# Two tables of edge sums instead of four in a graph layer on one Trainium2 core

### Which function is being tuned?

```python
def _L0_gnn_ref(x, rows, cols, edge_vals, weight1, weight2, gamma, beta):
    ...
    gathered = edge_vals[:, None] * x[cols]
    new_x = jax.ops.segment_sum(gathered, rows, num_segments=N_NODES)
    out1 = new_x @ hamilton1
    mean = jnp.mean(out1, axis=0)
    var = jnp.mean(jnp.square(out1 - mean), axis=0)
    out1 = (out1 - mean) * jax.lax.rsqrt(var + BN_EPS) * gamma + beta
    out1 = jnp.tanh(out1)
    return out1 @ hamilton2

x = x + _L0_gnn_ref(_layernorm(x, axis=-1), src, dst, edge_weight, ...)
```

### Which lines change?

The number of tables falls from four to two. All that is counted by it goes along: two clears, two loads per group, items alternate between two tables, and an add waits for the one two items earlier in place of four. VectorE sums a group by one addition; the loop for the further tables is empty. Nothing else changes; the ring stays at 8 rows.

```diff
-NTAB = 4
+NTAB = 2
 VR = 8
...
                             dve.wait_ge(part_in[g % 2], 16 * NTAB * (g // 2 + 1))
                             if g:
                                 dve.wait_ge(turned, g * GT)
-                            c.inc(v.tensor_tensor(nx[:, :, :], pt[:, 0, :, :], pt[:, 1, :, :], ALU.add))
+                            ins = v.tensor_tensor(nx[:, :, :], pt[:, 0, :, :], pt[:, 1, :, :], ALU.add)
                             for k in range(2, NTAB):
-                                c.wait()
+                                c.seq(ins)
                                 ins = v.tensor_tensor(nx[:, :, :], nx[:, :, :], pt[:, k, :, :], ALU.add)
-                                if k + 1 < NTAB:
-                                    c.inc(ins)
                             ins.then_inc(added, 1)
```

### What did one profiled run look like?

The page is one execution under the profiler, slowest core; times in us unless marked ns, Lnnn a source line. Parts: engine busy times, 40 slices in busy tenths (PEclk is TensorE's granted clock), DMA queues, the critical chain, the costliest instruction groups (busy, mean ns, idle before and its releaser), DMA issues. The chain is left out here.

```text
span 4421.0 us, 50311 instructions
## 1 busy us (share of the span) xinstructions
PE 2368.8 (54%) x10556; PEld 1793.8 (41%) x10557; DVE 1660.8 (38%) x3862; ACT 907.2 (21%) x2121; POOL 1801.0 (41%) x1583
## 2 busy tenths in 40 slices
PE   2377777863311113212898255666666675514982
PEld 1255655641211102101677123544554454414971
DVE  4122222222565532000001453556665665422435
ACT  1022222211111001000222011433333332201320
POOL 0288888880057753766000202344444441013012
PEclk7576677666655555655999567888888987656995
DMA  2767677664011101110111223344444442152232
GB/s 68 203 97 106 97 106 106 97 81 129 4 58 48 39 13 33 43 40 17 63 46 70 76 98 125 100 122 117 125 121 118 127 123 58 44 185 70 71 105 71
DMA packets 249959, 377.91 MB, mean 85 GB/s; under 512 B 42380, under 2 KB 202276, under 8 KB 243236
## 3 DMA queue, kind: packets, MB, share of 16 engines
q0 software_dynamic: 118560, 188.95, 22.0%
q1 hardware_dynamic: 118227, 162.21, 11.2%
q10 hardware_dynamic: 13104, 25.95, 1.6%
HBM read 245.26 MB, written 131.72 MB: 85 GB/s over the span
## 5 line engine op out<-in xcount | busy, mean ns | idle before, releaser
L1109 POOL DMA_INDIRECT sum_tab<-Vs,spot x416 | 676.3, 1626 | 309.4 <-ACT Vs L1085 187.9
L2169 POOL DMA_INDIRECT KV<-kv_tab,iS x448 | 428.3, 956 | 385.2 <-DVE msg L2269 211.8
L1044 PE MATMUL psV<-XN,Bs 128*128 x832 | 345.1, 544 | 178.0 <-issue 157.5
L2345 PE MATMUL psO<-msg,hot 128*128 128x264 f32 x896 | 325.9, 526 | 196.5 <-DVE msg L2269 116.8
L883 POOL DMA_INDIRECT by_dst_tab<-payS,posS x256 | 283.9, 1109 | 347.1 <-DVE payS L822 270.3
L2345 PEld LDWEIGHTS psO<-msg,hot 128*128 128x128 f32 x896 | 223.9, 262 | 262.6 <-issue 204.2
L1558 PE MATMUL psH<-XNT,W1s 128*128 128x320 f32 x640 | 197.5, 465 | 199.9 <-issue 124.4
L1044 PEld LDWEIGHTS psV<-XN,Bs 128*128 128x128 f32 x832 | 175.4, 253 | 315.4 <-issue 307.6
L1499 POOL DMA_INDIRECT hs<-h_tab,iS x256 | 243.6, 951 | 107.4 <-issue 82.1
L1569 PE MATMUL psY<-W2s,hT 128*128 128x256 f32 x800 | 187.3, 392 | 124.2 <-issue 124.2
L2334 PE MATMUL psQ<-Qs,hotT 128*128 x904 | 234.4, 405 | 36.1 <-ACT hotT L2407 27.6
(11 more groups left out here) (480 smaller groups left out, 4200.6 us busy)
## 6 DMA issues: line engine op xcount, KB each, us to landing
kb<-key_rows SPq DMA_DIRECT2D x26, 1024.0 KB
kb<-key_tab SPq DMA_DIRECT2D x16, 1024.0 KB
sum_tab<-zeros SPq DMA_DIRECT2D x4, 3328.0 KB, 20.5
parts<-sum_tab SPq DMA_DIRECT2D x20, 640.0 KB
ye_tab<-Ye SPq DMA_DIRECT2D x20, 640.0 KB
Y<-ye_tab SPq DMA_DIRECT2D x20, 640.0 KB
xn_tab<-xn SPq DMA_DIRECT2D x15, 640.0 KB
disp_tab<-blank ACTq DMA_DIRECT2D x5, 1792.0 KB
```

What stands on the lines that cost most here:

```text
L1044: ins = nc.tensor.matmul(psV[:, r % 4, x, :], Bs[:, q % 2, 2 * h + x, :], XN[:, bass.ds(t, 1), :].rearrange("p a d -> p (a d)"), start=Tru ...
L1109: pool.indirect_dma_start(out=sum_tabs[k], out_offset=bass.IndirectOffsetOnAxis(ap=spot[:, s, u:u + 1], axis=0), in_=Vs[:, j % VR, :], in_ ...
L2169: pool.indirect_dma_start(out=KV[:, s, u, :], out_offset=None, in_=kv_tab, in_offset=bass.IndirectOffsetOnAxis(ap=iS[:, s, u:u + 1], axis= ...
L2345: ins = nc.tensor.matmul(psO[:, x // 2, 0:AW], hot[:, QU * slot + x, :], msg[:, k % 2, x, :, :].rearrange("p h c -> p (h c)"), start=(x % ...
```

### How fast was the old version?

| | |
|---|---|
| time, median of 3 runs | 4420.66 us (4409.98 to 4432.9) |
| time of the profiled execution; its span | 4423.08 us; 4421.0 us |
| granted TensorE clock, mean | 0.714 |
| busy in the span: PE, DVE, ACT, POOL | 2368.8, 1660.8, 907.2, 1801.0 us |
| scatter-adds (L1109): number, first and last start | 416, 193.2 and 1000.2 us |
| clears of the tables (L956): KB each, issue to landing, least, median, most | 4 x 3328 KB; 9.3, 20.5, 32.1 us |
| loads of the tables (L1143): number, KB each | 20 x 640 KB |

### What did the forecast say?

GpSimd's 416 scatter-adds were taken to set the pace, each pair waiting for a landing. +46 (pairs) + 35 (late landings) - 34 (savings) = +47 us gave 4467 us, 8 times in 10 between 4415 and 4520 us.

### Did it help?

The kernel now needs 4.3% more time.

With two tables the kernel takes 4605.28 us (median of 10 runs, 4591.07 to 4621.85) against 4418.03 us for four tables in as many runs: ratio 1.0429, 95% interval 1.0408 to 1.0451, 187 us slower. The profiled execution has a span of 4616.7 us, 195.7 us more than before.

What follows compares the result with a forecast made beforehand.

Steps and rivals of the forecast that it cites:

- That the wait would bind: GpSimd's scatter-adds: with two tables each pair of issues (3.70 us) would wait for a landing of about 3.92 us.
- What a pair would cost: Scatter stage: a pair of issues takes 3.92 us in place of 3.70 us, over 208 pairs +46 us.
- ScalarE's start as a reason why the landing might be shorter: Scatter stage: 3.92 us includes ScalarE's start, so adds may land within 3.70 us; kernel 4387 us; chance of faster 0.14.
- Late landings: Scatter stage: late landings (5.28 us) no longer absorbed, +54 us, partly coinciding with slow issues, so +35 us.
- What is saved: Half the clears saves about 15 us; in the dense stage, loads 10 us and dropped adds 9 us; together -34 us.

### Why the forecast went the right way and was far too small

The forecast was slower by 47 us, to 4467 us, with 8 chances in 10 for 4415 to 4520 us; the kernel took 4605 us, 187 us more than before.

**The main cause.** In this kernel GpSimd issues no add to a table before the last add to it has landed. With four tables four issues (4 x 1.86 = 7.4 us) pass before the wait bites, with two tables only two (3.7 us), and a landing and GpSimd's start after it take 3.9 + 0.66 = 4.55 us. So GpSimd waits in every pair, and the 416 adds took 1037 us in place of 807. With the four tables kept and this wait alone set to two items back, the scatter stage took 1045 us and the kernel 5.2% longer; with it set to three items back (5.6 us of issues) undisturbed issues again came at their own pace, the stage took 841 us and the kernel 0.9% longer. With two tables and twice the rows in ScalarE's ring the stage still took 1045 us, so the ring isn't the cause.

The Trainium skill, "DMA: Bandwidth & Descriptors", section "Two DMAs through the same engine are not ordered", bears on why the wait is there: the ordering that a kernel author has is the completion semaphore, whose full increment means that the data has landed. No run here shows what is lost without the wait. The Trainium skill, same page, section "Anatomy of one DMA — SWDGE (gpsimd) path", gives about 2.0 us fixed, setup and completion handling together, and bytes / 436 GB/s for a DMA of GpSimd; for the 128 KB of one add that is an estimate of 2.3 us. Measured against that, the trace has 3.88 us from the start of the issue to ScalarE's copy behind the landing, 1.6 us more, and the measured time counts; only without the 1.55 us of the issue itself are 2.33 us left, near the estimate.

**That the wait would bind: right.** The landing of 3.9 us was read correctly off ScalarE's copies in the trace before (a copy into a slot of the ring starts when the add that read the slot has landed), and it is the same after: 3.99 us at the start of the stage, 3.88 us in its middle, with two tables and with four tables and the shorter wait. Over all copies that waited for a landing the median is 3.91 us before and 3.90 us after.

**What a pair would cost: the step that failed.** The forecast took the landing as seen by ScalarE, 3.92 us, for the whole length of a pair and got +0.22 us for each of 208 pairs, 46 us. It left out GpSimd's own start: from the landing to its next issue GpSimd needs 0.66 us more than ScalarE needs to start its copy, so a pair should have been put at 3.92 + 0.66 = 4.58 us. A pair lasts 4.59 us in the median of the trace, so the term is 208 x (4.59 - 3.71) = 183 us. The forecast even counted ScalarE's start as a reason why the landing might be shorter, and did not ask what GpSimd's own start takes. The trace before had one place that shows it. The add issued at 954.29 us landed so late (11.28 us to ScalarE's copy) that GpSimd stood still with four tables too:

```profile
954.29 1.55 POOL L1109 DMA_INDIRECT sum_tab<-Vs,spot  x1 [0.30 <-issue]
...
965.57 0.59 ACT L1085 COPY Vs<-psV 128x512 f32<-128x512 f32 x1 [10.07 <-DMA sum_tab<-Vs,spot]
966.23 1.55 POOL L1109 DMA_INDIRECT sum_tab<-Vs,spot  x1 [4.82 <-ACT Vs L1085]
```

Copy and issue wait for that landing, and the issue starts 0.66 us after the copy. The 0.30 us between undisturbed issues is no measure of it. What fills the 0.66 us is known only in part: with one more wait and its count between the landing's wait and the issue they became 0.76 us; the rest stays open.

**Late landings: the right order, somewhat low.** Adds that land later than the usual 3.9 us, which four tables mostly hide, were put at +35 us. The mean pair of after, from the first to the last of 416 issues, is 1036.66 / 415 x 2 = 5.00 us, 0.41 us above the median; before it was 806.96 / 415 x 2 = 3.89 us, 0.18 us above. 208 x (0.41 - 0.18) = 48 us, which is all that the median pair doesn't explain, slow issues included. With the wait three items back, where undisturbed adds were not held up, the stage grew by 34 us.

**What is saved: about right, 32 us for 34.** VectorE's first comparison of the keys starts at 166.34 us in place of 177.20, and the first scatter-add 10.9 us earlier, for 15 forecast, as two clears fewer stand ahead of the loads in the queue. That is one trace against one; over all traces taken the first add starts at 188.8 to 197.0 us with four tables and at 177.3 to 182.3 us with two. The dense stage gained 20.7 us, for 19 forecast: with half the bytes to load, the third group's sum starts 11.5 us sooner after the last add, and one addition per group in place of three saves 9.2 us behind it.

Together 183 + 48 - 32 - 2 (the rest) = +197 us, against 195.7 us between the two profiled executions. The first two terms share out one measured difference, so it is their split that the median shows, not their sum.

### What carries over to other kernels?

Count the buffers behind a wait in time: the issues that pass before the wait binds must last longer than the landing plus the waiting engine's own start. Read that start off the waiting engine itself, at a place where it stood still, not off another engine that waits for the same event. Short of that, every round of the buffers here paid the whole round trip; three items back was enough for undisturbed adds (+0.9%, late landings still felt), two was not (+5.2%).

### What did the runs show of the hardware?

On the same landing GpSimd's next indirect DMA started 0.66 us after ScalarE's copy, in the median of each of the four kernels that wait two or three items back in the old order of waits and at the one place of the kernel before, though 0.30 us are enough between issues that need not wait. One wait with a count more behind the landing's made it 0.76 us. Two engines that wait for one event can end up beside each other so that the trace names the faster one's work as the slower one's releaser; of the 295.8 us under that label here only the one wait of 166.4 us, for the first rows of the stage, was a wait for the copy as far as the runs tell. Ahead of every other issue the copy of its rows had ended at least 2.9 us before; 30 of the other 147 gaps are the ordinary 0.30 us, and the rest, about 120 us, were waits for landings.
